# Layer 0 self attention: the staggering of a round's four tiles, one by one instead of two and two

**Profile.** The page is one execution under the profiler, slowest core; times in us unless marked ns, Lnnn a source line. Parts: engine busy times, 40 slices in busy tenths (PEclk is TensorE's granted clock), DMA queues, the critical chain, the costliest instruction groups (busy, mean ns, idle before and its releaser), DMA issues. The chain is left out here.

```text
span 2148.4 us, 36365 instructions
## 1 busy us (share of the span) xinstructions
PE 1853.3 (86%) x13224; PEld 1452.4 (68%) x13225; DVE 1034.5 (48%) x1606; ACT 627.7 (29%) x1356; POOL 382.4 (18%) x312
## 2 busy tenths in 40 slices
PE   5999999999968777728999977778099999999994
PEld 5988888888844544426888843335088888888883
DVE  3555555554533535442656432625705374757702
ACT  2333333333311011004555521112033333333331
POOL 0000000000000101032333340000423233233324
PEclk9999999999979787758999977888599999999997
DMA  7611111111020000044555635440714363645503
GB/s 288 221 55 54 54 44 54 52 53 47 6 111 2 3 2 2 3 148 134 184 163 174 221 98 212 181 157 0 256 43 129 115 195 117 193 163 162 155 20 127
DMA packets 109855, 236.29 MB, mean 110 GB/s; under 512 B 9864, under 2 KB 9992, under 8 KB 109776
## 3 DMA queue, kind: packets, MB, share of 16 engines
q1 hardware_dynamic: 91120, 193.73, 27.4%
q10 hardware_dynamic: 13536, 24.65, 3.5%
q0 software_dynamic: 5120, 16.78, 2.4%
HBM read 199.93 MB, written 35.19 MB: 109 GB/s over the span
## 5 line engine op out<-in xcount | busy, mean ns | idle before, releaser
L1269 POOL TENSOR_TENSOR x_hl<-rows,x_hh 128x512 fp32r<-128x512 f32 x138 | 194.4, 1409 | 395.4 <-ACT x_hh L1318 395.4
L1227 DVE CAST x_w1h<-x_stage 128x1024 fp32r<-128x1024 f32 x96 | 104.8, 1091 | 287.5 <-PE x_HP L1369 286.2
L1386 PE MATMUL x_YP<-x_w2l,x_hh 128*128 128x512 f32 x552 | 228.4, 414 | 0.5 <-ACT rows L1324 0.5
L1364 PE MATMUL x_HP<-x_w1l,x_xh 128*128 128x512 f32 x552 | 221.5, 401 | 3.7 <-ACT x_xh L1297 3.7
L1365 PE MATMUL x_HP<-x_w1h,x_xh 128*128 128x512 f32 x552 | 217.4, 394 | 0.0
L1387 PE MATMUL x_YP<-x_w2h,x_hh 128*128 128x512 f32 x552 | 217.0, 393 | 0.0
L1303 ACT ACTIVATE rows<-x_HP 128x512 f32<-128x512 f32 x138 | 82.6, 599 | 383.8 <-PE x_HP L1369 383.7
L99 PE MATMUL c_KV<-c_ctxl,c_wkh 128*128 128x258 f32 x512 | 157.7, 308 | 18.1 <-DVE c_ctxl L330 18.1
L1369 PE MATMUL x_HP<-x_w1h,x_xl 128*128 128x512 f32 x552 | 149.3, 392 | 0.0
L1390 PE MATMUL x_YP<-x_w2h,x_hl 128*128 128x512 f32 x552 | 148.6, 391 | 0.0
L423 ACT ACTIVATE c_kT<-c_KV,c_bk 128x257 f32<-128x257 f32 x128 | 61.0, 477 | 292.4 <-PE c_KV L101 292.4
(11 more groups left out here) (252 smaller groups left out, 3362.7 us busy)
## 6 DMA issues: line engine op xcount, KB each, us to landing
x_stage<-in_w SPq DMA_DIRECT2D x192, 512.0 KB, 4.1
c_ctxT<-in_ctxT SPq DMA_DIRECT2D x32, 516.0 KB, 4.7
l_ctxT<-in_ctxT SPq DMA_DIRECT2D x32, 516.0 KB, 8.4
l_ctxn<-in_ctx SPq DMA_DIRECT2D x32, 512.0 KB, 6.4
sent<-c_zero SPq DMA_DIRECT2D x2, 6144.0 KB, 27.8
rows<-sent ACTq DMA_DIRECT2D x48, 256.0 KB, 3.3
back<-rows ACTq DMA_DIRECT2D x46, 256.0 KB, 2.7
c_vspread<-v_last SPq DMA_DIRECT2D x32, 256.0 KB, 3.8
```

What stands on the lines that cost most here:

```text
L1227: dve.tensor_copy(high, stage[:, q % RING])
L1269: pool.tensor_tensor(hl[:, 4 * c:4 * c + 4, :].rearrange("p k n -> p (k n)"), g[c % 2], hh[:, 4 * c:4 * c + 4, :].rearrange("p k n -> p (k ...
L1364: pe.matmul(HP[:, c % 2, :], xh[:, k, :], w1l[:, k, cols], start=(k == 0), stop=False)
L1386: pe.matmul(YP[:, 0, :], hh[:, k, :], w2l[:, k, :], start=(k == 0), stop=False)
```

**Timings so far.**

| what | value |
|---|---|
| time, median of 3 runs | 2152.45 us (2145.83 to 2153.45) |
| profiled execution, span | 2148.4 us |
| PE busy | 1853.3 us (86%), 13224 instructions |
| VectorE (DVE) busy | 1034.5 us (48%) |
| ScalarE (ACT) busy | 627.7 us (29%) |
| self attention of layer 0, router included | about 628 to 928 us of the span |

**Computes.**

```python
qkv = layernorm(x) @ qkv_weights                # 512 -> 1536
a = softmax(tril * (q @ k.T / sqrt(32)) + NEG)  # per head, 32 x 32
x = x + a @ v
hs = layernorm(x)                               # _L0_ffn_ref
Q, K, V = hs @ q_w + q_b, hs @ k_w + k_b, hs @ v_w + v_b
ao = softmax(Q[..., :16] @ K.T / sqrt(16)) @ V  # not causal
mla_out = ao @ o_w + o_b
```

**Modification.** The four slots of a round form four groups of one instead of two groups of two. Steps, instructions and buffers of each tile stay the same; a round has twelve turns instead of ten. All five engines' orders follow from it.

```diff
@@ phase_self0
-        GROUPS = ((0, 1), (2, 3))
+        GROUPS = ((0,), (1,), (2,), (3,))
```

**After the run.** The edit cost 1.3% of the run time.

| | kernel before | changed kernel |
|---|---|---|
| time, median | 2149.81 us (2145.83 to 2153.45, 4 runs) | 2179.75 us (2170.80 to 2183.74, 4 runs) |
| ratio, 95% interval | 1 | 1.0134 (1.0099 to 1.0169) |
| profiled execution, span | 2148.4 us | 2168.9 us |
| TensorE's first transposes to the router's first | 631.00 to 915.47, 284.5 us | 629.89 to 938.48, 308.6 us |

The change costs 29.9 us. The profiled execution, the fastest of the four, is 20.5 us longer than the one of before, and the attention stage alone 24.1 us.

What follows compares the result with a forecast made beforehand. TensorE was taken to set the time in layer 0's two self attention rounds; 35 - 3 - 8 + 3 - 1 = 26 us a round, 52 us in all, gave 2204 us, range 2176 to 2238 us.

Steps and rivals of the forecast that it cites:

- The mechanism and the direction: Layer 0's self attention: each product waits until the slot's one bank is emptied; single tiles leave that unfilled; slower 93%.
- The step that failed: Q to K behind VectorE's in-order softmax0 and add_heads: waits of about 2.4, 4.4 and 4.4 us for tiles 1 to 3.
- ScalarE's part: Waits for ScalarE's copy: 1.3 us for each of four K copies a round, about 1.5 us for each of four outputs.
- The waits together: Waits of TensorE for banks to be emptied: a round gains 35 us; about 3 us of such waits were there already.
- What was to come back: Stops in blocks of small matmuls, about 22 us a round, may shrink by 8 us with single tiles.
- The clock: Granted clock falls to 0.50 in thin stretches, 0.84 as products resume; more gaps may cost 3 us a round.
- The start: Start of the pipeline, with one tile fewer in front, gives back 1 us a round.
- The strongest counter-case: Small matmuls run without stops during waits, real waits halve (16 us): about 2145 us; faster 3%, within half a per cent 4%.

**Why the time rose by 30 us, and by less than the forecast 52.**

**The main cause.** Each slot has one PSUM bank for Q, K, V and the latent products, and with groups of one, the products of a slot follow one another. TensorE then waits for VectorE's transpose or ScalarE's copy to empty the bank, three times a tile. The trace of the changed kernel has 23.4 us of such waits, that of before 1.0 us, and a turnaround costs more than its wait shows: 0.95 us instead of 0.69 us from K to V. With K and the latent V put into a second bank, the single tiles took 2144.0 us instead of 2179.6 us, 35.6 us less. The same second bank under the pairs changed nothing (2151.2 us against 2153.0 us). And pairs whose products were merely ordered slot by slot took 2190.0 us, back to 2150.6 us with the second bank. So the second bank is worth 35.6 us to single tiles. In the traces the attention stage alone is 31.5 us shorter with it; where the rest lies isn't shown. Single tiles with two banks beat pairs with two banks by 7.2 us; the last 1.9 us, between the pairs with two banks and with one, is within the spread. 35.6 - 7.2 - 1.9 is the 26.6 us by which the changed kernel, measured once more, was slower than before (2179.6 us against 2153.0 us).

The Trainium skill, "PSUM — Partial Sum Buffer", section "Summary: rules for kernel authors", advises to target a different bank while PSUM is being read and a matmul runs. These runs agree: the other bank took all 23.4 us of the waits away.

**The mechanism and the direction** were forecast rightly: a product waits until its bank is emptied, and with single tiles nothing fills that time. The size was not: 52 us were forecast, 30 us came, and the measured time lies within the stated range near its lower end of 2176 us.

**The step that failed** is the size of the waits behind VectorE's in-order work. VectorE empties the bank of Q only behind the softmax of the tile before (softmax0) and, from the third tile on, the sum over heads and the norm of the tile before that one (add_heads). The prediction put this wait at 2.4, 4.4 and 4.4 us at tiles 1 to 3. The first round of the changed kernel has 1.80, 0.96 and 0.81 us; tile 0 has 0.81 us, where 1.5 was forecast. For the latent product it had 1.4, 5.3, 2.2 and 2.5 us; the trace has 0.91, 1.75, 0.98 and 0.98. The longest of each kind:

```profile
656.07 3.70 PE L937 MATMUL s_R<-s_wqkv,s_xT 128*128 128x512 f32 x8 [1.80 <-DVE s_qT L800]
724.36 1.99 PE L937 MATMUL s_R<-s_latw,s_xT 128*128 128x256 f32 x8 [1.75 <-DVE s_kn L837]
```

Here is VectorE at tile 2, from the heads of tile 0 (L821) and the softmax of tile 1 (L805) to the transpose that empties the bank (L800):

```profile
665.86 0.69 DVE L821 TENSOR_TENSOR s_sm<-s_AT,s_ri 128x512 f32<-128x512 f32 x1 [6.92 <-PE s_AT L947]
...
669.80 0.68 DVE L805 SCALAR_TENSOR_TENSOR s_sm<-s_AT,table 128x512 f32<-128x512 f32 x1
...
672.72 0.71 DVE L787 STREAM_TRANSPOSE s_pT<-s_sm 128x512 f32<-128x512 f32 x1 [0.70 <-ACT s_sm L907]
...
674.40 0.72 DVE L800 STREAM_TRANSPOSE s_qT<-s_R 128x512 f32<-128x512 f32 x1
```

The chain is as described, but it takes 9.3 us (665.86 to 675.12), not 4.7 + 5.2 + 0.8 = 10.7. On the other side TensorE needs longer than was reckoned. Its small matmuls take 3.4 us (665.76 to 669.17), with a stop of 1.80 us in them, and its Q 5.11 us, not 2.5 and 3.76. That makes 8.5 us instead of 6.3 us, so Q is done just about when VectorE gets there. The prediction took Q's length at the dense pace, then added slow products and credited stops in sums of their own. But the terms aren't additive: a stop or a slow product that runs beside a VectorE chain fills a wait instead of adding to it. That this filling is what shrank the waits is read from the two timelines; no run isolates it.

**ScalarE's part.** From K to V, where ScalarE's copy empties the bank, 1.3 us was forecast four times a round; the wait shown is 0.69 us, the delay from start to start 0.95 us. The four outputs were put at 1.5 us each and show 0.83, 0.56, 2.02 and 0.56 us.

**The waits together.** 35 us a round were forecast. The first round has 4.4 (before K), 2.8 (before V), 4.6 (before the latent V) and 4.0 us (outputs), 15.7 us, and what the waits hide adds 12 x 0.2 = 2.4 us: about half.

**What was to come back.** The stops of the small matmuls were to shrink by 8 us a round; idle time without a named wait fell from 44.5 to 36.7 us, 3.9 us a round. Most of that is something else. Two of the 22 stops of the kernel before, 2.85 us each, are waits for VectorE's transposed softmax: TensorE goes on at 703.88 us, 0.10 us after the end of this row of VectorE, and in the second round at 846.22 us, 0.10 us after the same transpose there.

```profile
703.07 0.71 DVE L787 STREAM_TRANSPOSE s_pT<-s_sm 128x512 f32<-128x512 f32 x1
```

The changed kernel doesn't have them, which gives back 2.85 us a round that the prediction had counted among the stops. The real stops are 20 in both kernels and fell only from 38.8 to 36.4 us, 1.2 us a round.

**The clock** was to cost 3 us a round. The first product after small matmuls or an idle stretch is slow, as forecast, and with single tiles more products come first in this way. Six of the eight Q products of the changed kernel take 5.09 to 5.40 us instead of 3.70, 9.1 us in all. The four blocks of six products of the kernel before take 23.83, 22.56, 21.67 and 7.13 + 14.00 us, where six at the dense pitch take 5 x 3.43 + 3.70 = 20.85, so they lose 5.5 us. That is 1.8 us a round more at Q, K and V, of the right sign. The stage's mean granted clock doesn't show it, for it rose from 0.80 to 0.86: it is a mean over time, waits included. What the clock did to the whole stage no run isolates.

**The start** did give about 1 us: the first transposes begin at 629.89 instead of 631.00. In the first round the wait for the weights' DMA took it back, 4.0 us instead of 2.2 us.

**The strongest counter-case**, stops vanishing and halved waits, had the waits about right (15.7 us a round against its 16) but not the stops, which stayed.

**What to carry to other kernels.**

Before splitting a group of independent tiles, look at what its second member covers: a chain of uses of one PSUM bank needs either another tile's product between any two of them or a second bank. Give it the bank first; then the finer staggering can show its own gain, here 7 us. When adding up waits, walk both engines' timelines through one turn with the measured lengths, stops and slow starts included, instead of summing each effect on its own.

**What the runs showed of the hardware.**

The stops at small matmuls come at an even count. In the kernel before, TensorE ran 178 small matmul instructions after a stretch of products, stopped for 1.79 us, ran 78 and then these, each with a weight load of its own:

```profile
691.62 0.61 PE L947 MATMUL s_AT<-s_kn,s_qT 32*32 32x32 f32 x49
694.45 1.93 PE L947 MATMUL s_AT<-s_kn,s_qT 32*32 32x32 f32 x128 [2.22 <-issue]
697.84 1.29 PE L947 MATMUL s_AT<-s_kn,s_qT 32*32 32x32 f32 x79 [1.46 <-issue]
```

Between the stops are 127 (78 + 49) and 128 matmul instructions. With as many weight loads, 128 make 256 instructions. The Trainium skill, "Runtime: NRT & Kernel Launch", section "Instruction fetch mechanics", states that instructions are fetched in blocks of 256 and that crossing from one to the next is mostly hidden. The count agrees, and the trace shows the fetches, as packets of about 16 KB on a DMA queue of their own. From 687 to 698 us there are three (packets, MB, share of 16 engines):

```profile
q8 instruction: 3, 0.05, 1.8%
```

They begin at 688.5, 692.0 and 695.5 us; the stops end at 690.85, 694.45 and 697.84 us. In 20 of the 22 stops of the kernel before, TensorE goes on 1.2 to 1.6 us after such a packet has landed. These 20 make 38.8 us, so here the fetch is not hidden. That it is their cause is read from these times; no run isolates it.

The attention stage takes 38 such packets (0.62 MB) in the kernel before, in the changed one and in both with two banks. What differs is how many of them meet a stretch of small matmuls: 20 stops and 38.8 us in the kernel before, 20 and 36.4 us with single tiles, 18 and 34.3 us with single tiles and two banks, 22 and 43.8 us with pairs and two banks. While products run, no such stop shows.
